# Splitting the first expert stage two and two, and finishing batch 2's page tables inside it

## The diff under test

The first layer's parts become batches (0, 1) and (2, 3), 40 pairs each. In the last token phase of the first layer GpSimd builds the first 18 of batch 2's 32 table pairs; VectorE builds the other 14 in the first five pairs of the expert phase, three a pair, and lists them at pair 8. Batch 3's routing, tables and list follow 9 pairs later than before, so that 32 pairs and not 24 stand ahead of the loops. Row gathers of a part wait only for the normalised rows of its own batches, and the first four only for the tiles whose buffers they take over. Two clearings (`owner`, `listed_f`) move to a later step of the routing.

```diff
-PARTS = {0: ((0, 1, 2), (3,)), 1: ((0, 1), (2,), (3,))}
+PARTS = {0: ((0, 1), (2, 3)), 1: ((0, 1), (2,), (3,))}
...
+HOSTED_LATE = 32
...
+                                        "normed": layer * B + batches[-1] + 1})
...
+            before = phases[ph["n"] - 1] if ph["n"] else {"chained": False}
+            ph["late"] = before["hosts"] if ph["kind"] == "E" and before["chained"] else None
+            ph["begun"] = HOSTED_LATE if ph["late"] else HOSTED if ph["hosts"] else NS
...
             def slot_rows(ph):      # GpSimd
-                for s in range(NS):
-                    gp.wait_ge(token_stored[s].sem, 16 * ph["tokens_before"])
-                    gp.wait_ge(norm_stored[s].sem, 32 * ph["tokens_before"])
...
                     gp.wait_ge(list_ready.sem, part["lists"])
+                    for s in range(NS):
+                        gp.wait_ge(norm_stored[s].sem, 32 * part["normed"])
                     for i in range(first, first + part["pairs"]):
+                        if i < NS:
+                            gp.wait_ge(token_stored[i].sem, 16 * ph["tokens_before"])
...
-                            gp.indirect_dma_start(rows[:, i % NS, t, :], None, norm_d,
+                            gp.indirect_dma_start(rows[:, i % NS, t, :], None, norm_d[0:(part["batches"][-1] + 1) * S],
...
-                    for n in range(INVERSE):
+                    for n in range(INVERSE if ph["next"] or not ph["chained"] else BEGUN_LATE):
                         build(ph["hosts"], n)
...
             (VectorE, token phase)
-                        if i == (4 if ph["next"] else 3) or i == 5:
+                        if i in (4, 5):
                             next(hosted)
...
-                    if hosted:
+                    if hosted and not ph["chained"]:
                         list_slots(ph["hosts"])
...
             (VectorE, route_slots)
                     step(dve.memset(taken[:], 0.0))
-                    step(dve.memset(owner[:], 0.0))
-                    step(dve.memset(listed_f[:], 0.0))
                 yield
...
+                if ph["start"]:
+                    step(dve.memset(owner[:], 0.0))
+                    step(dve.memset(listed_f[:], 0.0))
...
                 def between(i):      # VectorE, expert phase
-                    if i < ROUTE_CHUNKS:
+                    if ph["late"]:
+                        for n in range(BEGUN_LATE + 3 * i, min(BEGUN_LATE + 3 * i + 3, INVERSE)):
+                            build(ph["late"], n)
+                        if i == LATE - 1:
+                            list_slots(ph["late"])
+                        i -= LATE
+                    if 0 <= i < ROUTE_CHUNKS:
                         next(hosted)
...
                 def between(i):      # TensorE, expert phase
+                    if ph["late"]:
+                        n = BEGUN_LATE + 3 * (i - 2)
+                        if BEGUN_LATE <= n < INVERSE:
+                            invert(ph["late"], n, min(n + 3, INVERSE))
+                        i -= LATE
...
-INVERTED_LAST = (0, 0, 4, 9, 14, 20, 32)
+BEGUN_LATE = INVERTED_CHAINED[-1]        # 18
+LATE = 9
```

More of the change, by code:

```diff
@@ L397, in macaron_kernel @@
                                         "table": sum(len(PARTS[q]) for q in range(layer)) + part + 1,
-                                        "lists": sum(len(PARTS[q]) for q in range(layer)) + part + 1})
+                                        "lists": sum(len(PARTS[q]) for q in range(layer)) + part + 1,
+                                        "normed": layer * B + batches[-1] + 1})
                     all_pairs += part_pairs(batches)
@@ L442, in macaron_kernel @@
                 ph["hosts"] = next(q for q in phases if q["kind"] == "T" and (q["layer"], q["b"]) == (ph["layer"], B - 1))
+        for ph in phases:
+            before = phases[ph["n"] - 1] if ph["n"] else {"chained": False}
+            ph["late"] = before["hosts"] if ph["kind"] == "E" and before["chained"] else None
+            ph["begun"] = HOSTED_LATE if ph["late"] else HOSTED if ph["hosts"] else NS
         def inverse_width(ph):
@@ L1417, in between @@
                         list_slots(host)
-                begun = HOSTED if host else NS
+                begun = ph["begun"]
                 summed = PB // 2 if ph["last"] else 0
@@ L1650, in token_turn @@
                     r = ph["hosts"]
-                    pe.wait_ge(route.sem, r["route"] + ROUTE_PICKED + ROUTE_RESET * r["start"] + 2)
+                    pe.wait_ge(route.sem, r["route"] + ROUTE_PICKED + ROUTE_RESET_FIRST * r["start"] + 2)
                 turn_pair(lambda t, c: xn[:, i % NS, t, c * P:(c + 1) * P], k, tr_pe.sem)
@@ L1691, in tokens @@
                 listed_late = phases[ph["n"] - 1]["hosts"] if ph["chained"] else None
-                inverted_by = INVERTED_BY if not ph["chained"] else INVERTED_CHAINED if ph["next"] else INVERTED_LAST
+                inverted_by = INVERTED_CHAINED if ph["chained"] else INVERTED_BY
                 for i in range(PB + 2):
@@ L1793, in between @@
                         invert(ph["hosts"], n, min(n + 3, INVERSE))
-                begun = HOSTED if ph["hosts"] else NS
+                begun = ph["begun"]
                 head, spans = begun, []
@@ L2071 @@
 ROUTE_RESET = 5
+ROUTE_RESET_FIRST = 3
 ROUTE = ROUTE_OWNED + 7
```

## The computation

```python
def _moe_forward(x, router_w, router_bias, up_proj, gate_proj, down_proj, sh_gate, sh_up, sh_down):
    flat = x.reshape(Bb * Tt, D)
    logits = flat @ router_w.T                                   # 16 experts, each token picks 2
    topk_scores, topk_idx = jax.lax.top_k(logits + router_bias, TOPK)
    topk_scores = jax.nn.softmax(topk_scores, axis=-1)
    combine = combine.at[jnp.arange(N)[:, None], topk_idx].add(topk_scores)
    up_all = jnp.einsum('nd,kde->nke', flat, up_proj)
    gate_all = jnp.einsum('nd,kde->nke', flat, gate_proj)
    down_all = jnp.einsum('nke,ked->nkd', jax.nn.silu(gate_all) * up_all, down_proj)
    out = jnp.einsum('nk,nkd->nd', combine, down_all)
    sh_hidden = jax.nn.silu(flat @ sh_gate.T) * (flat @ sh_up.T)
    return (out + sh_hidden @ sh_down.T).reshape(Bb, Tt, D)

x = L0_attn_hidden_states                                        # (4, 2048, 256)
x = x + 0.5 * _L0_ffn_ref(_layernorm(x), ...)
x = x + _L0_attn_ref(_layernorm(x), ...)
x = x + 0.5 * _L0_ffn_ref(_layernorm(x), ...)
```

## Baseline

| what | before |
|---|---|
| median of 3 runs | 1723.94 us (1719.58 to 1726.46) |
| the profiled execution, its span | 1726.6 us |
| TensorE matmuls busy | 1425.9 us (83%) |
| VectorE busy | 1059.8 us (61%) |
| GpSimd busy | 843.6 us (49%) |
| ScalarE busy | 616.9 us (36%) |

### Profiler output for the unedited kernel

One profiled execution on the slowest core, in us unless ns is written; L12 is line 12 of the kernel. 1 busy time (PEld: TensorE's weight loads), 2 busy tenths in 40 slices (PEclk: granted clock), 3 DMA queues, 4 the chain that ended last, 5 costly groups with the idle time before them and its releaser, 6 DMA issues. The chain is left out here.

```text
span 1726.6 us, 35940 instructions
## 1 busy us (share of the span) xinstructions
PE 1425.9 (83%) x11410; PEld 1210.6 (70%) x11411; DVE 1059.8 (61%) x3355; ACT 616.9 (36%) x1254; POOL 843.6 (49%) x1060
## 2 busy tenths in 40 slices
PE   3989996999998888988888987899885639899760
PEld 3878884999996666856685657799754429699650
DVE  4687773844446777577868677344577656574433
ACT  2333331444444533343323432244442213244320
POOL 4526758666665210131066103876544534766756
PEclk9999998999999998999899998999998768999885
DMA  3553412555756121421233112256734551366665
GB/s 111 177 174 95 134 63 70 169 171 170 171 170 186 54 74 62 131 72 50 80 98 99 32 50 80 86 177 172 184 96 129 163 179 50 112 162 180 199 188 177
DMA packets 175220, 215.74 MB, mean 125 GB/s; under 512 B 18800, under 2 KB 156144, under 8 KB 175088
## 3 DMA queue, kind: packets, MB, share of 16 engines
q0 software_dynamic: 28416, 77.63, 17.9%
q1 hardware_dynamic: 100976, 92.32, 16.9%
q10 hardware_dynamic: 45696, 44.05, 7.4%
HBM read 119.56 MB, written 94.37 MB: 124 GB/s over the span
## 5 line engine op out<-in xcount | busy, mean ns | idle before, releaser
L775 POOL DMA_INDIRECT rows_and_results<-normalised_by_token,rows_of_slots x336 | 320.4, 954 | 177.7 <-PE bank L1605 101.9
L1385 DVE TENSOR_TENSOR rows_transposed_low<-bank,rows_transposed_high 128x512 fp32r<-128x512 f32 x168 | 116.0, 690 | 246.9 <-ACT rows_transposed_high L894 246.9
L718 POOL DMA_INDIRECT gathered_results<-slot_results,slot x128 | 123.3, 963 | 262.2 <-DVE combined_rows L1444 178.0
L1622 PE MATMUL bank<-expert_gate_up_high,rows_transposed_high 128*128 x672 | 205.0, 305 | 24.4 <-DVE rows_transposed_low L1385 23.7
L790 POOL TENSOR_SCALAR keys_high<-iota,place_in_page_of_choice 128x128 fp32r<-128x128 f32 x96 | 58.0, 604 | 279.2 <-issue 214.6
L1623 PE MATMUL bank<-expert_gate_up_low,rows_transposed_high 128*128 x672 | 189.9, 283 | 0.0
L1624 PE MATMUL bank<-expert_gate_up_high,rows_transposed_low 128*128 x672 | 189.7, 282 | 0.0
L1781 PE MATMUL bank<-expert_down,hidden_work 128*128 x672 | 178.8, 389 | 3.1 <-DVE hidden_work L1401 2.2
L1622 PE MATMUL bank<-rows_transposed_high,shared_gate_up_high 128*128 128x256 f32 x512 | 161.7, 316 | 0.8 <-DVE hidden_work L1118 0.6
L1623 PE MATMUL bank<-rows_transposed_low,shared_gate_up_high 128*128 128x256 f32 x512 | 154.9, 303 | 0.0
L1624 PE MATMUL bank<-rows_transposed_high,shared_gate_up_low 128*128 128x256 f32 x512 | 154.6, 302 | 0.0
(11 more groups left out here) (277 smaller groups left out, 3647.4 us busy)
## 6 DMA issues: line engine op xcount, KB each, us to landing
slot_results<-rows_and_results ACTq DMA_DIRECT2D x168, 256.0 KB, 2.3
partial_sums<-rows_and_results SPq DMA_DIRECT2D x96, 256.0 KB, 2.2
rows_and_results<-partial_sums SPq DMA_DIRECT2D x72, 256.0 KB, 3.5
normalised_by_token<-normalised_rows SPq DMA_DIRECT2D x64, 256.0 KB, 3.1
rows_and_results<-in_L_attn_hidden_states SPq DMA_DIRECT2D x32, 256.0 KB, 3.3
normalised_rows<-partial_sums SPq DMA_DIRECT2D x24, 256.0 KB, 3.2
out<-normalised_rows SPq DMA_DIRECT2D x24, 256.0 KB, 2.5
rows_and_results<-normalised_by_token,rows_of_slots POOLq DMA_INDIRECT x336
```

The source lines that it names most:

```text
L718: gp.indirect_dma_start(into[:, t, k, :], None, ys[part], bass.IndirectOffsetOnAxis(ap=slot[:, b, k, 2 * i + t:2 * i + t + 1], axis=0))\
L775: gp.indirect_dma_start(rows[:, i % NS, t, :], None, norm_d, bass.IndirectOffsetOnAxis(ap=listed[:, page:page + 1], axis=0))\
L1385: dve.tensor_tensor(flat(xt_l[:, k]), bank[k][:], flat(xt_h[:, k]).bitcast(F32), ALU.subtract)\
L1622: pe.matmul(out_, lh, rh, start=first, stop=False)
```

## On the chip

The edit saved 1.2% of the run time.

| | before | changed |
|---|---|---|
| median, first measurement | 1724.07 us (4 runs, 1719.58 to 1726.46) | 1705.89 us (4 runs, 1699.16 to 1712.58) |
| ratio to before, 95% interval | | 0.9881 (0.9843 to 0.9919) |
| measured again on another occasion | 1727.67 us (20 runs, 1717.82 to 1734.34) | 1707.58 us (6 runs, 1700.49 to 1714.63) |
| ratio to before, 95% interval | | 0.9899 (0.9866 to 0.9933) |
| span of the profiled execution | 1726.6 us | 1698.4 us |

The change made the kernel faster by 17 to 21 us: the medians differ by 18.2 and 20.1 us, the ratios stand for 20.5 and 17.4. The forecast was 1709.5 us, within 1703 to 1717.

The account below looks back on a forecast made before the run. The prediction took TensorE as the bound where the change acts, but starved between the last token pair and first expert pair. Gains of 18 us less 4 us coming back made 14 us: 1709.5 us, range 1703 to 1717.

Parts of the forecast that it names:

- three terms: Between last token pair and first expert pair: warm-up 14.0 us earlier, 3.2 us fewer gather waits, 1 us off warm-up matmuls.
- The starved stretch: TensorE between batch 3's last token pair and first expert pair, taking a table every 1.31 us; warm-up 14.0 us earlier.
- The gathers: Opening of the expert stage: first four row gathers issued beforehand, taking away 3.2 us of waits.
- The warm-up's clock: 16 warm-up matmuls ahead of the expert stage, 5.17 us, may lose 1 us at a clock that has not sagged.
- What comes back: 14 tables inside TensorE-bound expert pairs and batch 3's wider tables: 2, 1.5 and 0.5 us, 4 us lost.
- VectorE crowding: Expert pairs with three tables: 1.8 us added to VectorE's own 1.5 fills a pair of 3.3 us; 1.5 us allowed.
- batch 3's wider tables: Batch 3's tables built in the expert stage, 80 columns for 48; 0.5 us allowed.
- The way to the other side: First 32 expert pairs: VectorE becomes the bound, half a microsecond more each returns 16 us, 1726 us; slower given 0.02.

## Looking back

### Why the prediction was right

**The main cause.** The kernel became faster by 1.2% (1724.07 to 1705.89 us, interval 0.8 to 1.6%; 1.0% when measured again) because TensorE no longer stands and waits, between the last token pair and the first expert pair of the first layer, for GpSimd to build tables. From the last token pair's down matmuls to the first expert pair's (the gap) it took 34.02 us and now takes 15.42. That is 18.6 us; 1.04 us came back inside the expert stage, so 17.6 us are left at its end. The medians differ by 18.2 us and 20.1 us on two occasions, by ratio 20.5 and 17.4 us.

The forecast of 14 us was 18 us gained in the gap less 4 us lost in the stage. The 18 are 18.6, in part by luck, because its three terms were off by 0.75, 0.64 and -1.0 us, which nearly cancel. The 4 are 1.04, and that is where the forecast was too low.

**The starved stretch: right.** The forecast had the warm-up matmuls, 16 of them issued ahead of the expert stage only to keep TensorE busy, 14.0 us earlier. Counted from the last token pair's down matmuls they start after 2.98 us (263.44 to 266.42) and not after 17.73 us (265.89 to 283.62): 14.75 us. The Trainium skill (GPSIMD Engine Reference, section 4.1 Engine selection) advises VectorE for elementwise work and holds one-input operations on GpSimd to be "roughly line-rate". These are one-input operations, and here VectorE does the 128x128 one in 0.27 us where GpSimd takes 0.60, and the 128x112 one in 0.33 us where GpSimd takes 0.75: the advice is borne out by these rows, the exception isn't.

That GpSimd's pace was the cause is shown by a run that changes nothing else. With the old parts kept and twelve of the 32 tables given to VectorE at the end of the token phase, the gap fell by 7.5 us to 26.54 and the whole to 1715.5 us (0.9942, 0.9921 to 0.9963). With the two-and-two split and the loosened gather waits, but with GpSimd still building all 32 tables, each with 48 columns in place of 112, the gap fell by 6.6 us to 27.38 and the whole to 1718.7 us (0.9952, 0.9924 to 0.9980). The narrower tables, which the forecast did not see, are worth some 4.9 us of that, judged by when the last table arrives; a shorter listing and earlier gathers are in the rest, which no run takes apart. So about a third of the gap's gain needs no table moved; moving the last 14 out of the way, with the still earlier gathers that this makes possible, brought the other 12.0 us (27.38 to 15.42), 9.0 of them ahead of the warm-up.

**The gathers: right, a little high for the chain, and worth more than they looked.** The forecast took away 3.2 us of waits for row gathers. From the first transposes to the first expert pair's down matmuls it took 11.20 us (288.71 to 299.91) and now takes 8.99 (269.87 to 278.86), 2.2 us less; a wait of 1.4 us for VectorE while the pipeline fills is in its place. With the old waits for stored rows put back into the changed kernel, the first gather went out behind the last stored sums and the gap grew by 4.7 us (20.13 us, the whole 1715.0 us): 2.7 us until the transposes could start, 2.0 us behind them. Moving the tables without loosening those waits would have given up a quarter of the gain.

**The warm-up's clock: right, low.** 1 us was allowed, 1.64 us was measured: 283.62 to 288.71 is 5.09 us, 266.42 to 269.87 is 3.45. The granted clock of the window 264 to 292 us went from 0.76 to 1.00. In finer windows the kernel before stays at 1.00 up to 272 us and falls to 0.50, which is 1.2 GHz, while TensorE takes one small matmul every 1.31 us; most of the warm-up, from 283.62 us, runs at that level, and the changed kernel's runs at 2.4 GHz:

```profile
268.00:272.00 4.00, 0.96 (x3) 0.56 (x3) 0.57 (x1) 0.00 (x0) 4.00 (x7) 1.00 0.33 119
272.00:276.00 4.00, 1.24 (x3) 0.76 (x3) 0.00 (x0) 0.00 (x0) 4.00 (x7) 0.64 0.00 0
276.00:280.00 4.00, 1.38 (x3) 0.86 (x3) 0.00 (x0) 0.00 (x0) 4.00 (x7) 0.50 0.00 0
284.00:286.00 2.00, 2.00 (x6) 0.73 (x5) 0.00 (x0) 0.00 (x0) 1.44 (x2) 0.50 0.00 0
286.00:288.00 2.00, 2.00 (x9) 0.80 (x8) 0.00 (x0) 0.00 (x0) 1.63 (x2) 0.80 0.47 131
```

The Trainium skill (TensorE: Matmul & The Clock Gate, HAM oscillation) describes a wait between bursts of matmuls after which the next burst starts cold. The changed kernel without its warm-up agrees: it left TensorE waiting 3.89 us, the next matmuls took 0.41 us and not 0.28, and the gap was 16.51 us, longer than with the 3.45 us of warm-up in it. The kernel before differs in that it had no such single wait: its clock fell across many waits of 0.85 to 0.99 us with a small matmul between them.

**What comes back: the term that was mis-sized.** The forecast took 4 us for it: 2 us of matmuls, 1.5 us of VectorE crowding, 0.5 us for batch 3's wider tables. Measured: 1.04 us for the whole expert stage (245.86 us for 244.82). The VectorE part was off most. It had been summed from durations, 0.29 and 0.32 us a table, but in the stretch with three tables a pair a table starts every 0.41 us (277.36, 277.78 and 278.19 us), because the two instructions overlap. Three tables are then 1.24 us, not 1.8, and fit beside 1.5 us of own work into a pair of 3.24 us (transposes at 279.98, 283.22 and 286.47 us). VectorE even idles in these pairs: up to 300 us TensorE waits for it once, 1.4 us while the pipeline fills, against 1.30 us at the same place with the tables left on GpSimd. Its timeline in the changed kernel:

```profile
280.74 0.28 DVE L1369 TENSOR_SCALAR keys_low<-iota,place_in_page_of_choice 128x128 fp32r<-128x128 f32 x1
280.94 0.31 DVE L1370 TENSOR_SCALAR queries_high<-iota,page_of_choice,token_of_batch_plus_one 128x48 fp32r<-128x48 f32 x1
281.96 0.69 DVE L1395 TENSOR_TENSOR rows_transposed_low<-bank,rows_transposed_high 128x512 fp32r<-128x512 f32 x1 [0.71 <-ACT rows_transposed_high L903]
```

What remains is TensorE's own share: pairs with three inversion matmuls are 3.24 us apart, the one with two 3.13 (286.47 to 289.60 us), the first one without them 3.00 (289.60 to 292.60 us). That is 0.08 us a matmul where the forecast had 0.15, 1.1 us for the fourteen and not 2; three of them still fall into the gap, so 0.9 of the stage's 1.04 us are theirs. What batch 3's wider tables cost TensorE no run shows by itself; on VectorE the 32 instructions took 10.4 us for 10.1.

**The way to the other side: not reached.** It said that VectorE might become the bound over the first 32 pairs, while it routes, and hand 16 us back at half a microsecond a pair. The whole stage of 80 pairs grew by 1.04 us, so it did not. That VectorE can become the bound in single pairs is shown: with five tables a pair in three pairs in place of three in five, TensorE waited 2.4 us more for it, and gap and stage together grew by 3.5 us. The margin is between three and five tables a pair.

**What stays open.** The profiled executions differ by 28.2 us, 10.6 us more than gap and stage; the changed kernel's was one of its shortest (1700.45 us, median 1705.89). That part lies ahead of the boundary (2.5 us) and behind the expert stage (8.2 us), where both kernels do the same work but for 14 tables fewer in the last token phase. Such differences arise where the work is the same: a kernel that does the same as the changed one up to there reached the last token pair at 271.83 us and not 263.44, at a mean granted clock of 0.91 and not 0.95 in the token work; and 20 runs of the kernel before ranged over 16.5 us, the shortest at clocks of 0.923 to 0.927, the longest at 0.916 and 0.917. Why the clock is granted differently from run to run no run here shows, nor whether the change has any hold on it.

### What to carry to other kernels

Where the busiest engine starves between two stages, look for the slow helper whose queue must empty before the stage may start, and ask first which stage really needs its output; here a different grouping let the next stage start on data listed long before, and the late tables went to an engine with time to spare. Loosen the waits ahead of the prefetch at the same time: left as they were they took back 4.7 of 18.6 us. Look also whether a table gets narrower by the new grouping, here 112 columns to 48: with all 32 tables still on GpSimd the last one came 4.9 us sooner. When single runs spread over 15 us, read an effect of a few us between two milestones that enclose the edit, and size helper work by the distance between starts, not by durations, which overlap.

### What the hardware showed that was not expected

- The same token work ended 8.4 us apart in two executions, at a mean granted clock of 0.91 and 0.95 over 220 us, half of what the whole change brings; a change worth 3.5 us in the stage (five tables a pair) even came out with the lower median.
- Sixteen warm-up matmuls of 3.45 us, put after a pause of only 1 us, cost less than they take. Without them the gap was 1.1 us longer, because ScalarE waited for stored sums and TensorE, idle for 3.89 us, went on at a lower clock; with that wait moved as well it was 2.4 us shorter and not 3.45, since the first expert pair met a clock of 0.79.
- Two short VectorE instructions of a table, listed at 0.28 and 0.31 us, start 0.20 us apart (280.74 and 280.94 us), and the table after them 0.41 us after the first.
